# Rotating the keys of three head pairs in full on GpSimd, with the projections of a gated cross-attention block ahead of its scores

**Profiler page.** How to read it: one execution, slowest core, us unless ns; L and a number is a source line. 1 busy time by engine, 2 the same in 40 slices (tenths; PEclk the granted TensorE clock), 3 DMA queues, 4 the chain that set the end, 5 groups by cost and what they waited for, 6 DMA issues and landing times.

```text
span 51.5 us, 1076 instructions; the slowest of 8 cores (49.8 to 51.5 us)
## 1 busy us (share of the span) xinstructions
PE 46.8 (91%) x368; PEld 41.7 (81%) x368; DVE 31.5 (61%) x100; ACT 28.5 (55%) x81; POOL 15.3 (30%) x30
## 2 busy tenths in 40 slices
PE   1999969999699999999899999999999999999910
PEld 1777838887489988798899998879999999999900
DVE  0069445056988885899565944883998874204430
ACT  3713330576981599699868323020099999468000
POOL 4100009988888870000000000000000049981000
PEclk9999999999999999999999999999999999999999
DMA  0486799999999779995000000000000000000001
GB/s 0 125 116 95 189 386 352 309 299 309 274 318 334 245 309 376 296 344 207 29 22 0 0 19 0 0 0 0 0 0 0 0 0 0 0 0 0 13 0 51
DMA packets 2741, 6.46 MB, mean 125 GB/s; under 512 B 432, under 2 KB 1328, under 8 KB 2736
## 3 DMA queue, kind: packets, MB, share of 16 engines
q1 hardware_dynamic: 2736, 6.39, 41.4%
HBM read 6.32 MB, written 0.07 MB: 124 GB/s over the span
## 4 chain that ended last, share of the span: by engine, by line
PE 70%; DVE 11%; DMA 11%; SPq 2%; issue 1%
DMA qk<-in_qk 11%; PE sim L390 8%; DVE neg_max L594 7%; PE trp L390 7%; PE trp L337 5%; PE l_bank L404 5%; PE k_bank L404 5%; PE sim L325 4%; PE y_bank L404 3%; PE sim L329 3%; PE sim L327 3%; DVE pt_lo L604 2%; PE y_bank L371 2%; PE u_bank L270 2%; PE u_bank L268 2%; PE u_bank L269 2%
## 5 line engine op out<-in xcount | busy, mean ns | idle before, releaser
L849 POOL TENSOR_TENSOR b_parts<-b,r_w 128x1024 f32<-128x1024 f32 x1 | 1.9, 1897 | 22.9 <-DVE r_w L787 22.9
L376 PE MATMUL sim<-warm 128*128 128x256 bf16 x30 | 6.5, 390 | 1.0 <-POOL warm L807 1.0
L819 POOL TENSOR_SCALAR queries<-queries 32x128 f32<-32x128 f32 x12 | 6.3, 522 | 1.0
L604 DVE TENSOR_TENSOR pt_lo<-trp,pt_hi 128x512 fp32r<-128x512 f32 x8 | 5.4, 686 | 1.1 <-ACT pt_hi L514 1.0
L376 PEld LDWEIGHTS sim<-warm 128*128 128x128 bf16 x30 | 4.0, 138 | 2.4 <-POOL warm L807 1.0
L528 ACT ACTIVATE hidden<-up_scaled,small 128x128 f32<-128x128 f32 x12 | 3.7, 389 | 3.2 <-DVE up_scaled L725 3.2
L509 ACT ACTIVATE probs<-sim,neg_max 128x512 f32<-128x512 f32 x6 | 4.1, 687 | 2.5 <-DVE neg_max L594 2.5
L594 DVE TENSOR_REDUCE neg_max<-sim 128x1 f32<-128x512 f32 x6 | 3.9, 684 | 1.9 <-PE sim L329 1.8
L514 ACT ACTIVATE pt_hi<-trp 128x512 fp32r<-128x512 f32 x8 | 4.7, 597 | 0.6 <-PE trp L337 0.6
L337 PE MATMUL trp<-ident,probs 128*128 128x128 f32 x32 | 4.7, 275 | 0.2 <-DVE pt_lo L604 0.2
L337 PEld LDWEIGHTS trp<-ident,probs 128*128 128x128 f32 x32 | 3.6, 141 | 0.7 <-issue 0.7
(11 more groups left out here) (180 smaller groups left out, 116.6 us busy)
## 6 DMA issues: line engine op xcount, KB each, us to landing
w<-in_w SPq DMA_DIRECT2D x8, 512.0 KB, 13.1
qk<-in_qk SPq DMA_DIRECT2D x4, 128.0 KB, 5.4
wvo_raw<-in_wvo SPq DMA_DIRECT2D x1, 512.0 KB, 6.3
b<-in_b SPq DMA_DIRECT2D x1, 512.0 KB, 17.0
tokens<-in_tokens SPq DMA_DIRECT2D x2, 128.0 KB, 2.3
rope<-in_rope SPq DMA_DIRECT2D x1, 256.0 KB, 5.7
out_x<-y_acc SPq DMA_DIRECT2D x1, 64.0 KB, 1.6
small<-in_small SPq DMA_DIRECT2D x1, 31.0 KB, 3.3
```

What stands on the lines that cost most here:

```text
L376: T.matmul(sim[0][:, tile(0, 2)].rearrange("p (t q) -> p t q", q=P), warm[:], warm[:].rearrange("p (t q) -> p t q", t=1).broadcast_to([P, ...
L604: V.tensor_tensor(pt_lo[:, h // 2, :, h % 2, :], trp[h % 2][:].rearrange("p (k q) -> p k q", k=KT), pt_hi[:, h // 2, :, h % 2, :], ALU.sub ...
L819: G.tensor_scalar(queries[own, p, 1, :], queries[other, p, 0, :], -1.0, None, ALU.mult).then_inc(q_turned_ok, 1)
```

**Starting point.**

| what | value |
|---|---|
| time, median of 3 | 53.3 us (53.17 to 58.18) |
| profiled execution | 53.19 us, span of the slowest core 51.5 us |
| spans of all cores | 49.8 to 51.5 us |
| TensorE matmul busy | 46.8 us, 91% of the span |
| VectorE, ScalarE, GpSimd busy | 31.5, 28.5, 15.3 us |
| granted TensorE clock, every core | 0.996 to 1.000 of full speed |
| last instruction of the attention on TensorE | 32.5 us after the start |

**Task.**

```python
x = x + tanh(g_xattn) * xattn(ctx, layernorm(x))          # ctx: 256 tokens, x: 256 latents
x = x + tanh(g_ffn) * moe(layernorm(x))

def xattn(c, l):                                           # 8 heads of 64
    xn, ln = layer_norm(c) * gamma_x + beta_x, layer_norm(l) * gamma_l + beta_l
    q = (ln @ Wq) * 64 ** -0.5
    k = concat([rope(xn @ Wk), ln @ Wk])                   # only the context's keys are rotated
    v = concat([xn @ Wv, ln @ Wv])
    return softmax(q @ k.T) @ v @ Wo                       # per head, 512 keys
    # rope(k) = k * cos + concat([-k[32:], k[:32]]) * sin, per head

def moe(z):                                                # 8 experts, 512 hidden, top 2 by router
    w = top2_normalised(softmax(z @ Wr + br))
    return sum(w[e] * (relu(z @ W1[e] + b1[e]) @ W2[e] + b2[e]) for e in range(8))
```

**Patch.** For pairs two to four the key is rotated in full before the scores. The sines have the opposite sign pattern; VectorE's two products stay. GpSimd copies the four blocks of 32 partitions of the sine product to their exchanged places and adds the cosine product, into the same tile as the latents' keys. A head's scores are then one product over 512 keys. Pair one keeps its accumulation of two. All key projections are plain float32 products, and GpSimd's splitting is gone. The weights of pair two are loaded ahead of the rope table. Each tile gets a bank from a table, most semaphores are per pair or per head, and all engines have new orders.

```diff
-        SPLIT = 2
-        keys_t_parts = [sb(f"keys_t_{n}", [P, KT * P], F32R) for n in ("hi", "lo")]
-        wk_parts = [sb(f"wk_{n}", [P, NP - SPLIT, P], F32R) for n in ("hi", "lo")]
         w_vo = sb("w_vo", [P, NH, D])
-        queries = sb("queries", [P, NP, 2, P])
+        queries = sb("queries", [P, NP + 1, P])
         k_parts = sb("k_parts", [P, NP, 2, S])
-        k_latents = sb("k_latents", [P, NP, S])
+        k_shifted = sb("k_shifted", [P, NP, S])
+        k_all = sb("k_all", [P, NP, 2 * S])
         neg_max = sb("neg_max", [P, NH])
-        probs = sb("probs", [P, 4, KT * P])
+        probs = sb("probs", [P, NH, KT * P])
...
+        ctx_turn_banks = [banks[7], banks[6]]
+        lat_turn_banks = [banks[3], banks[2]]
+        key_ctx_banks = [banks[6], banks[0], banks[2], banks[6]]
+        key_lat_banks = [banks[3], banks[4], banks[5], banks[1]]
+        query_banks = [banks[4], banks[1], banks[7], banks[0]]
+        keys_bank = banks[5]
+        vo_banks = [banks[1], banks[2]]
+        score_banks = [banks[3], banks[4], banks[0], banks[7], banks[3], banks[7], banks[2], banks[1]]
+        turn_banks = [banks[6], banks[4], banks[6], banks[5], banks[5], banks[7], banks[3], banks[5]]
+        u_banks = [banks[4], banks[0], banks[7], banks[6]]
+        y_banks = [banks[2], banks[3], banks[4], banks[1], banks[7], banks[3], banks[2], banks[4]]
...
+            sp.dma_start(qk[1][:, KEY:TURNED], qk_in[:, 1]).then_inc(ld_qk[1], 16)
             sp.dma_start(rope[:], rope_in).then_inc(ld_rope, 16)
-            for p in range(1, NP):
+            for p in range(2, NP):
...
-            def project(dst, p, columns):
-                if p < SPLIT:
-                    return T.matmul(dst, qk[p][:, KEY, :], keys_t[:, columns], start=True, stop=True)
-                pe.wait_ge(keys_t_lo_ok, 1)
-                pe.wait_ge(wk_lo_ok, p - SPLIT + 1)
-                return three(dst, [w[:, p - SPLIT, :] for w in wk_parts], [k[:, columns] for k in keys_t_parts], start=True, stop=True)
             def project_context(p):
                 pe.wait_ge(ld_qk[p], 16)
-                if p > 1:
-                    pe.wait_ge(rope_mul, 1 if p == 2 else p)
-                if p:
-                    project(key_banks[p][0][:, 0:S], p, CONTEXT).then_inc(kc_ok, 1)
-                    return
-                for t in range(QT):
-                    pe.wait_ge(ctx_t_ok, t + 1)
-                    last = T.matmul(key_banks[p][0][:, tile(t)], qk[p][:, KEY, :], keys_t[:, tile(t)], start=True, stop=True)
-                last.then_inc(kc_ok, 1)
+                pe.wait_ge(ctx_t_ok, QT)
+                T.matmul(key_ctx_banks[p][:, 0:S], qk[p][:, KEY, :], keys_t[:, CONTEXT], start=True, stop=True).then_inc(kc_ok[p], 1)
             def project_latents(p):
-                if p == 1:
-                    pe.wait_ge(rope_mul, 2)
-                elif p:
-                    pe.wait_ge(lat_ok[p - 1], 1)
-                project(key_banks[p][1][:, 0:S], p, LATENTS).then_inc(kl_ok, 1)
+                pe.wait_ge(ld_qk[p], 16)
+                pe.wait_ge(lat_t_ok, QT)
+                T.matmul(key_lat_banks[p][:, 0:S], qk[p][:, KEY, :], keys_t[:, LATENTS], start=True, stop=True).then_inc(kl_ok[p], 1)
             def project_queries(p):
+                pe.wait_ge(ld_qk[p], 16)
+                pe.wait_ge(lat_t_ok, 1)
                 if p == 0:
                     pe.wait_ge(turned_ok, 1)
-                else:
-                    pe.wait_ge(ld_qk[p], 16)
-                if p == 2:
-                    pe.wait_ge(q_ok[1], 1)
-                for v, w in enumerate((QUERY, TURNED) if p == 0 else (QUERY,)):
+                for v, w in enumerate((TURNED, QUERY) if p == 0 else (QUERY,)):
                     last = T.matmul(query_banks[p][:, tile(v)], qk[p][:, w, :], keys_t[:, tile(OWN)], start=True, stop=True)
-                last.then_inc(q_mm, 1)
+                last.then_inc(q_mm[p], 1)
+            def keys_to_tokens(part):
+                pe.wait_ge(lat_t_ok if part else ctx_t_ok, QT)
+                for kt in range(part * QT, (part + 1) * QT):
+                    last = T.transpose(keys_bank[:, tile(kt)], keys_t[:, tile(kt)], ident)
+                last.then_inc(keys_tok_tr, 1)
             def scores(p):
                 pe.wait_ge(q_ok[p], 1)
+                pe.wait_ge(lat_ok[p], 1)
+                heads = score_banks[2 * p:2 * p + 2]
                 if p:
-                    pe.wait_ge(q_turned_ok, 4 * p)
-                pe.wait_ge(lat_ok[p], 1)
-                pe.wait_ge(rope_mul, p + 1)
-                if 0 < p < NP - 1:
-                    pe.wait_ge(exp_ok, 2 * p)
-                heads = score_banks[2 * p:2 * p + 2]
+                    pe.wait_ge(turn_added, p)
+                    for c, sims in enumerate(heads):
+                        T.matmul(sims[:], queries[rows(c), p + 1, :], k_all[rows(c), p, :], start=True, stop=True).then_inc(sim_ok[p], 1)
+                    return
+                pe.wait_ge(rope_ok[p], 1)
                 for c, sims in enumerate(heads):
-                    T.matmul(sims[:, LATENTS], queries[rows(c), p, 0, :], k_latents[rows(c), p, :], start=True, stop=True)
+                    T.matmul(sims[:, LATENTS], queries[rows(c), 1, :], k_all[rows(c), p, LATENTS], start=True, stop=True)
                 for c, sims in enumerate(heads):
-                    T.matmul(sims[:, CONTEXT], queries[rows(c), p, 0, :], k_parts[rows(c), p, 0, :], start=True, stop=False)
+                    T.matmul(sims[:, CONTEXT], queries[rows(c), 1, :], k_parts[rows(c), p, 0, :], start=True, stop=False)
                 for c, sims in enumerate(heads):
-                    T.matmul(sims[:, CONTEXT], queries[rows(c), p, 1, :], k_parts[rows(c), p, 1, :], start=False, stop=True).then_inc(sim_ok, 1)
+                    T.matmul(sims[:, CONTEXT], queries[rows(c), 0, :], k_parts[rows(c), p, 1, :], start=False, stop=True).then_inc(sim_ok[p], 1)
...
-            def turn_queries(p):
-                pool.wait_ge(q_ok[p], 1)
+            def turn_keys(p, n):
+                pool.wait_ge(rope_ok[p], 1)
                 for block in range(4):
                     own, other = (slice(b * HEAD_DIM // 2, (b + 1) * HEAD_DIM // 2) for b in (block, block ^ 1))
-                    G.tensor_scalar(queries[own, p, 1, :], queries[other, p, 0, :], -1.0, None, ALU.mult).then_inc(q_turned_ok, 1)
-            def split_weights(p):
-                hi, lo = (w[:, p - SPLIT, :] for w in wk_parts)
-                pool.wait_ge(ld_qk[p], 16)
-                G.tensor_copy(hi, qk[p][:, KEY, :]).then_inc(wk_hi_ok, 1)
-                pool.wait_ge(wk_hi_ok, p - SPLIT + 1)
-                G.tensor_tensor(lo, qk[p][:, KEY, :], hi, ALU.subtract).then_inc(wk_lo_ok, 1)
+                    G.tensor_copy(k_shifted[own, p, :], k_parts[other, p, 1, :]).then_inc(shifted_ok, 1)
+                pool.wait_ge(shifted_ok, 4 * n)
+                G.tensor_tensor(k_all[:, p, CONTEXT], k_parts[:, p, 0, :], k_shifted[:, p, :], ALU.add).then_inc(turn_added, 1)
             pool.wait_ge(ld_qk[0], 16)
-            G.tensor_scalar(by_halves(qk[0][:, TURNED]), by_halves(qk[0][:, QUERY])[:, :, ::-1, :], -1.0, None, ALU.mult).then_inc(turned_ok, 1)
-            pool.wait_ge(ctx_t_ok, QT)
-            pool.wait_ge(lat_t_ok, QT)
-            G.tensor_copy(keys_t_parts[0][:], keys_t[:]).then_inc(keys_t_hi_ok, 1)
-            pool.wait_ge(keys_t_hi_ok, 1)
-            G.tensor_tensor(keys_t_parts[1][:], keys_t[:], keys_t_parts[0][:], ALU.subtract).then_inc(keys_t_lo_ok, 1)
-            split_weights(2)
-            pool.wait_ge(wk_lo_ok, 1)
-            turn_queries(1)
-            pool.wait_ge(q_turned_ok, 4)
-            split_weights(3)
-            pool.wait_ge(wk_lo_ok, 2)
-            turn_queries(2)
-            turn_queries(3)
-            pool.wait_ge(q_turned_ok, 12)
+            G.tensor_copy(by_halves(qk[0][:, TURNED]), by_halves(qk[0][:, QUERY])[:, :, ::-1, :]).then_inc(turned_ok, 1)
+            pool.wait_ge(turned_ok, 1)
+            turn_keys(1, 1)
+            pool.wait_ge(turn_added, 1)
+            turn_keys(2, 2)
+            pool.wait_ge(turn_added, 2)
+            turn_keys(3, 3)
```

More of the change, by code:

```diff
@@ L151, in flamingo_kernel @@
         warm = sb("warm", [P, P], BF16)
[L153 to L164, removed]
+        HIGH_ORDER = (0, 1, 3, 2, 4, 5, 7, 6)
+        banks = [bank(f"bank{n}") for n in range(8)]
+        ctx_turn_banks = [banks[7], banks[6]]
[9 more added lines that the diff above has]
+        y_banks = [banks[2], banks[3], banks[4], banks[1], banks[7], banks[3], banks[2], banks[4]]
+        warm_bank, centred_bank, wide_bank, logit_bank = banks[6], banks[5], banks[7], banks[4]
+        up_banks = [banks[6], banks[0], banks[1], banks[2]]
+        down_banks = [banks[3], centred_bank, logit_bank]
         ld_ctx, ld_x, ld_small, ld_rope, ld_wvo, ld_b2 = (sem(f"ld_{n}") for n in ("ctx", "x", "small", "rope", "wvo", "b2"))
@@ L185, in flamingo_kernel @@
```

(175 more changed lines are left out.)

174 lines of the change are left out of this document (81 added, 93 removed).

**Effect.** Faster: a run takes 3.6% less time than it did.

The changed kernel takes 51.15 us, median of 5 (50.97 to 55.9), against 53.3 us before, also a median of 5. The recorded ratio is 0.9636, 95% interval 0.9571 to 0.9702, which is 1.9 us less; the two medians by themselves differ by 2.15 us. The profiled execution took 51.15 us, with a span of 49.1 us on its slowest core against 51.5 us.

The account below looks back on a forecast made before the run. TensorE narrowly sets the pace from key projections to last head: 1.0 us net work and 1.0 us idle make 2.0 us off, less 0.2 us for ScalarE and VectorE, giving 51.5 us, range 50.4 to 53.1 us.

Parts of the forecast that it names:

- Less work on TensorE: Pairs two to four: second context products removed, 1.3 us; four plain float32 projections add 0.3 us; 1.0 us net off.
- Another 1.0 us from idle time: TensorE's early idle time goes through projections ahead of the scores, private banks and semaphores: 1.0 us, with smaller waits later.
- GpSimd just in time: GpSimd's copies and addition, some 2.5 us a pair, finish before TensorE wants them near 13, 16.6 and 17.5 us.
- the dear copies: GpSimd copies that move across partitions cost 0.9 us instead of 0.4, so pair four is ready near 23 us.
- What ScalarE and VectorE hold back: Up to the last head, ScalarE and VectorE keep nearly all their work and come closer to being the limit: 0.2 us back.
- The other side: Pair four's scores and everything queued behind wait on TensorE for slow copies: 54.5 us; slower by over 2% at 0.10.

**Why the prediction was right.**

The prediction was 51.5 us, in a range of 50.4 to 53.1 us, and faster by over 2% at 0.68. The kernel took 51.15 us, 0.9636 of 53.3 us (0.9571 to 0.9702).

**The main cause.** TensorE is the limit up to the last head. It got less to do, because keys rotated in full need one score product instead of two over the context, and it got orders in which this work is ready when its turn comes. Each gives about half. With the old form of the scores put back into the changed kernel, the mean span of cores at full clock is 49.30 us against 48.21 us of the changed kernel and 50.20 us of the kernel before, all run side by side: 1.09 us for the rotation, 0.90 us for the orders, banks, loads and plain projections. The rotation does not pay without the orders: with the new arithmetic alone in the old orders the kernel took 52.87 us beside 52.78 us, ratio 0.9994 (0.9952 to 1.0037).

**Less work on TensorE, forecast as 1.3 us for the second context products, less 0.3 us for the dearer projections.** The mechanism is right, and the first term a little large: 1.09 us measured. The traces have three groups of 0.43 us gone, while one wait of 0.17 us for GpSimd came in. The projections were not measured alone. In the kernel before three split products took 0.44 to 0.47 us from their start to the next group's, and not the 0.36 us of the forecast; plain ones take 0.44 to 0.54 us in the changed kernel. That makes some 0.2 us for four of them, an estimate.

**Another 1.0 us from idle time.** The size is about right, 0.90 us net of the projections, but only half of it is idle time. Between the first projection and the last head, on the slowest cores, the waits of TensorE that the trace names fall from 0.68 us (0.51 for VectorE's copy of latent keys, 0.17 for the low parts of the probabilities) to 0.17 us. The rest is less or cheaper work, which the forecast took as unchanged. The transposes of the context's keys to tokens now run ahead of the first projection, while its weights are still loading, which takes 0.2 us out of the stretch. The transposes of the probabilities of two heads in a row take 0.2 us less in sum, and the projections and queries together 0.3 us less, although four of them became dearer. None of this was forecast, so it is in part luck that the term came out near 1.0 us.

**GpSimd just in time.** Forecast: copies of 0.4 us and an addition of 0.7 us, counted as 2.5 us a pair, pairs ready near 12.4, 14.9 and 17.4 us. Measured: 0.39 and 0.73 us, 2.6 us a pair with the gaps between them, ready at 13.0, 15.6 and 18.2 us. The forecast had GpSimd start at 9.9 us, and it started at 10.42 us, since the first rope product of pair two ended only at 10.3 us. TensorE wanted the last pair at 18.18 us and not at 17.5, so the lateness cost only 0.17 us: two errors nearly cancelled. Making the last pair's four copies twice made TensorE wait 1.35 to 1.59 us on seven cores and 0.86 us on one. Leaving them out is worth 0.3 us at most, by estimate: without them the mean span was 1.35 to 1.4 us under that of the kernel with the old form of the scores at equal clocks (49.91 against 51.30 us, 49.08 against 50.43 us), and the full rotation alone accounts for 1.09 us of it at full clock and for more at a lower one.

The price of a copy was taken from casts that stay in their partitions. The kernel before had nearer rows, a multiplication across partitions and one within them:

```profile
11.04 2.33 POOL L819 TENSOR_SCALAR queries<-queries 32x128 f32<-32x128 f32 x4
7.67 0.54 POOL L829 TENSOR_SCALAR qk<-qk 128x128 f32<-128x128 f32 x1 [6.17 <-DMA qk<-in_qk]
```

Across partitions one took 0.52 us, within them 0.54 us, for the same 128 columns: crossing showed no surcharge, and that is the evidence against the dear copies. The Trainium skill (GPSIMD Engine Reference, section 3.2, "Cross-partition — where GPSIMD wins") says that links between GpSimd's cores let it move data across partitions. The rows agree in so far as 32 partitions copied to 32 others took 0.39 us for 256 columns, between the 0.29 us for 128 and the 0.61 us for 512 of casts within their partitions; that the links carried them no run shows.

**What ScalarE and VectorE hold back, forecast as 0.2 us.** Nothing shows this term. ScalarE was busy 4.00 of 4.00 us between 22 and 26 us in the changed kernel, as TensorE was, and TensorE shows no wait for it there, nor for VectorE anywhere between the first projection and the last head.

**What the prediction did not see.** It summed the work removed and the idle time removed as if they were independent. They are not: in the old orders pair four is multiplied with the rope table so late that GpSimd finishes it at 20.7 us, and TensorE waits 1.15 us, about as much as the arithmetic saves. With pair four's copies left out in those orders (the halves are not exchanged then) the kernel took 52.41 us beside 53.11 us, ratio 0.9915 (0.9867 to 0.9964), so 0.6 us of that was GpSimd; a wait of 0.61 us for VectorE took over the rest. The new orders project the context keys of all pairs ahead of the first scores, so that VectorE has multiplied pair four at 13.2 us instead of 18.0, and that is what turns the arithmetic into time. Nor did it see the clock: run again on another chip, the changed kernel had 0.85 as mean clock on four to six of its cores in every execution and took 55.91 us beside 52.71 us. On its cores at full clock it was still the faster one, 48.21 against 50.20 us.

**The other side.** The slower case rested on copies of 0.9 us across partitions. They took 0.39 us, so it did not come about. Its 54.5 us does not follow from its own times either: pair four at 23 us instead of 17.5 us is 5.5 us late, and no run tested how much of that the kernel would have absorbed.

**What to carry to other kernels.**

When work moves from the engine at the limit to an idle one, ask when the idle engine gets its input, not only how long it works: here 2.6 us of GpSimd per pair ended in a wait of TensorE of 0.17 us or of 1.15 us, depending on when VectorE was told to make its input. Test a change of arithmetic and a change of order apart; one of them can measure as nothing and still be half of the gain. A large share of the chain that ended last is no measure of what can be won there: GpSimd had 14% of it, some 7 us, the only wait for GpSimd on TensorE was 0.17 us, and taking 1.8 us of copies out is worth 0.3 us at most by estimate. And repeat a faster kernel on another chip with the clocks listed: this one was 4% faster in one batch and 6% slower in another, where only its cores at reduced clock were the slower ones.

**What the runs showed that was not expected.**

The new orders ran at a lower clock far more often. Counting executions in which some core had a mean granted clock under 0.98, it was 44 of 47 for the changed kernel and its variants with the new orders, in four batches of runs, and 3 of the 53 others for which clocks are at hand, of the kernel before and its variants with the old orders (one of the 3 on a single core, at 0.966); the changed kernel itself had it in 2 of 5 executions in one batch and in 6 of 6 in the next (55.91 us beside 52.71 us). Core 0 of such an execution of the changed kernel:

```profile
8.00:10.00 2.00, 2.00 (x14) 1.80 (x14) 1.29 (x3) 0.85 (x4) 0.17 (x1) 1.00 1.18 380
10.00:12.00 2.00, 2.00 (x15) 1.56 (x15) 1.77 (x5) 1.19 (x4) 1.74 (x5) 0.97 0.96 303
12.00:14.00 2.00, 2.00 (x16) 1.27 (x14) 1.45 (x4) 0.12 (x1) 1.76 (x5) 0.81 0.86 279
```

TensorE was busy without a gap before the clock fell from 1.00, its level of 2.4 GHz, to 0.81, and the clock stayed there to the end of the span. Core 4 of the same execution was just as busy from 8 to 14 us (2.00 of 2.00 us in each window) and stayed at 1.00. In the executions of this batch cores fell in pairs. So the core's own activity alone does not decide it. What does stays open, and so does why the new orders have it so often. The Trainium skill (TensorE: Matmul & The Clock Gate, Part 1) describes a peak-current limiter that sets the clock to 13/16, which is 0.8125; the 0.81 of the traces agrees with that figure. The page has it take a whole die; here cores 0 and 1 of a die were at a mean of 0.85 while cores 2 and 3 ran at 1.00, and by this the measurement differs. No run here tells whether it is that limiter.

A second surprise came with the copies made twice. All cores were at 0.81 before TensorE's wait for the copies. From 20 to 22 us, behind it, cores 1, 5 and 7 were granted 0.51, 0.50 and 0.50, near the level of 1.2 GHz (waits of 1.59, 1.52 and 1.55 us), cores 4 and 6 stayed at 0.81 (1.51 and 1.49 us), and cores 2 and 3 were back at 1.00 (1.35 and 1.50 us). Breaks of nearly the same length ended in three ways, and no run here shows why.
